# Transposed value products in two grouped attentions, with the inverse sums spread through memory

**Profiler page.** One profiled execution on the slowest core, in us unless ns is written; L12 is line 12 of the kernel. 1 busy time (PEld: TensorE's weight loads), 2 busy tenths in 40 slices (PEclk: granted clock), 3 DMA queues, 4 the chain that ended last, 5 costly groups with the idle time before them and its releaser, 6 DMA issues. The chain is left out here.

```text
span 2028.6 us, 29682 instructions
## 1 busy us (share of the span) xinstructions
PE 1818.5 (90%) x10637; PEld 1274.4 (63%) x10644; DVE 1228.1 (61%) x2690; ACT 827.8 (41%) x1739; POOL 235.7 (12%) x270
## 2 busy tenths in 40 slices
PE   5899999999999999995688883689999999998999
PEld 3566656866875884883355552546757667576776
DVE  4433357657657657666767776876575665755343
ACT  2222254345336336334666664544343343532222
POOL 1111121003003003002100002810000000000111
PEclk9899999999999999997899997989999999999999
DMA  6300020000000000002100003030000000000000
GB/s 242 147 1 0 1 74 1 1 11 1 1 1 11 1 1 1 1 1 93 74 2 12 1 2 156 1 121 1 1 11 1 11 1 1 0 1 1 1 1 21
DMA packets 11984, 51.39 MB, mean 25 GB/s; under 512 B 1856, under 2 KB 3136, under 8 KB 9280
## 3 DMA queue, kind: packets, MB, share of 16 engines
q1 hardware_dynamic: 11840, 49.49, 6.4%
HBM read 48.44 MB, written 1.05 MB: 24 GB/s over the span
## 5 line engine op out<-in xcount | busy, mean ns | idle before, releaser
L686 ACT ACTIVATE l1x_probs<-l1x_ps_s,l1x_small 128x640 f32<-128x640 f32 (+1 forms) x128 | 120.0, 938 | 282.2 <-DVE l1x_small L536 282.2
L534 DVE TENSOR_REDUCE l1x_small<-l1x_ps_s 128x1 f32<-128x640 f32 (+1 forms) x128 | 114.0, 891 | 110.5 <-PE l1x_ps_s L767 110.5
L790 PE MATMUL l1x_ps_o<-l1x_v,l1x_probsT 128*128 128x128 f32 x1408 | 178.0, 275 | 0.0
L686 ACT ACTIVATE l3x_probs<-l3x_masked,l3x_small 128x512 f32<-128x512 f32 x128 | 92.4, 722 | 199.1 <-DVE l3x_small L541 199.1
L790 PEld LDWEIGHTS l1x_ps_o<-l1x_v,l1x_probsT 128*128 128x128 f32 x1408 | 167.5, 192 | 1.4 <-issue 1.4
L541 DVE CUSTOM_DVE_ANT_0 l3x_masked<-l3x_ps_s,weights 128x512 f32<-128x512 f32 x128 | 88.2, 691 | 80.0 <-PE l3x_ps_s L764 80.0
L790 PE MATMUL l3x_ps_o<-l3x_v,l3x_probsT 128*128 128x128 f32 x1024 | 136.0, 276 | 0.0
L764 PE MATMUL l1x_ps_s<-l1x_kT,l1x_qT 128*128 128x512 f32 x256 | 133.8, 605 | 0.0
L764 PE MATMUL l3x_ps_s<-l3x_kT,l3x_qT 128*128 128x512 f32 x256 | 131.9, 597 | 0.0
L1143 PE MATMUL l0f_ps_u<-weights,l0f_xnT 128*128 128x512 f32 (+1 forms) x320 | 126.5, 539 | 0.0
L790 PEld LDWEIGHTS l3x_ps_o<-l3x_v,l3x_probsT 128*128 128x128 f32 x1024 | 124.5, 192 | 1.5 <-issue 1.4
(11 more groups left out here) (406 smaller groups left out, 3649.7 us busy)
## 6 DMA issues: line engine op xcount, KB each, us to landing
weights<-in_ctxT SPq DMA_DIRECT2D x10, 512.0 KB, 4.0
weights<-in_l0f_d SPq DMA_DIRECT2D x1, 2176.0 KB, 23.4
weights<-in_l0f_g SPq DMA_DIRECT2D x1, 2112.0 KB, 15.4
weights<-in_l0f_u SPq DMA_DIRECT2D x1, 2112.0 KB, 19.8
l0x_ctxT<-in_ctxT SPq DMA_DIRECT2D x4, 512.0 KB, 9.1
l0x_ctx<-in_ctx SPq DMA_DIRECT2D x4, 512.0 KB, 9.8
weights<-in_l1x_wq SPq DMA_DIRECT2D x1, 2048.0 KB, 11.4
weights<-in_l1x_wo SPq DMA_DIRECT2D x1, 2048.0 KB, 15.8
```

What stands on the lines that cost most here:

```text
L534: c = link(nc.vector.tensor_reduce(negmax[:, u:u + 1], ps_s[:, u % 2, 0:keys(j)], AX_X, ALU.max, negate=True))
L686: nc.scalar.activation(probs[:, u % 2, 0:keys(j)], src, ACT.Exp, bias=negmax[:, u:u + 1], scale=query_rs(u) if rope else -1.0, accum_out=r ...
L790: last = nc.tensor.matmul(ps_o[:, h, :], probsT[:, u % 2, k, :], v[:, k, g * HD:(g + 1) * HD], start=(k == 0), stop=(k == n - 1))
```

**Timings so far.**

- median of 3 executions: 2031.39 us (2029.32 to 2032.5)
- the profiled execution, its own time: 2030.79 us
- its span in the profile: 2028.6 us
- mean granted TensorE clock: 0.966 of full speed
- TensorE matmul busy: 1818.5 us (90%)
- VectorE busy: 1228.1 us (61%)
- ScalarE busy: 827.8 us (41%)
- GpSimd busy: 235.7 us (12%)
- moved by DMA: 51.39 MB, mean 25 GB/s

**Task.**

```python
# layer 1 (16 heads of 128, 4 key/value heads, each serving rep = 4 heads)
k_full = jnp.repeat(jnp.concatenate([k_ctx, k], axis=1), rep, axis=2)
v_full = jnp.repeat(jnp.concatenate([v_ctx, v], axis=1), rep, axis=2)
scores = jnp.einsum('blhd,bmhd->bhlm', q, k_full) * scale + mask
probs = jax.nn.softmax(scores, axis=-1)
out = jnp.einsum('bhlm,bmhd->blhd', probs, v_full)
return out.reshape(B, L, NUM_HEADS * HEAD_DIM) @ wo
...
# layer 3 (the same sizes of heads)
scores = jnp.einsum('bhsd,bhed->bhse', q, k) * scale
scores = scores + attention_mask[:, None, :, :]
probs = jax.nn.softmax(scores.astype(jnp.float32), axis=-1).astype(q.dtype)
out = jnp.einsum('bhse,bhed->bhsd', probs, v)
return out.transpose(0, 2, 1, 3).reshape(b, s, NH * HD) @ Wo
...
x = x + _L1_xattn_ref(_layernorm(x, axis=-1), ctx_2048, ...)
...
x = x + _L3_xattn_ref(_layernorm(x, axis=-1), ctx_2048, ...)
```

**Change tried.** The value product takes the values as the stationary operand and the transposed probabilities as the moving one, so that `ps_o` holds the heads already transposed, with the head dimension on the partitions and the queries along the free axis. The four head transposes on TensorE and the copy on ScalarE are gone. The factor of a query now stands along the free axis and has to be the same on all partitions: VectorE inverts the four sums of a group in a step ahead, SyncE stores the 128 x 4 numbers to a row in memory, waits for that, and loads the row onto all 128 partitions (2 KB each). VectorE multiplies `ps_o` by these factors, read with a stride of four, straight into `headsT`. The output product and the addition to the residual stand one loop step earlier.

```diff
--- before.py
+++ after.py
@@ -377,13 +377,15 @@
         raw, squares = sb("raw", [P, 3, REP, HD]), sb("squares", [P, 2, REP, HD])
         unit, turned = sb("unit", [P, 2, REP, HD]), sb("turned", [P, 2, REP, HD]) if rope else None
         probs, probsT = sb("probs", [P, 2, KT * P]), sb("probsT", [P, 2, KT, P])
-        heads, headsT = sb("heads", [P, 2, REP, HD]), sb("headsT", [P, 2, REP, P])
+        headsT = sb("headsT", [P, 2, REP, P])
+        rinv_all = sb("rinv_all", [P, 2, P * REP])
         kT = sb("kT", [P, NKV, KT * P])
         v = sb("v", [P, KT, NKV * HD])
         qT = sb("qT", [P, TB, NH, P])
         NU = TB * NKV
         U = TB * NH
         NG = U // REP
+        rinv_rows = nc.dram_tensor(f"{name}_rinv", (B * NG, P * REP), F32, kind="Internal").ap()
         ss = sb("ss", [P, KT + NU, REP])
         rs = sb("rs", [P, KT + NU, REP])
         negmax = sb("negmax", [P, U])
@@ -395,12 +397,12 @@
         setup, dve_chain = sem("setup"), sem("dve_chain")
         (ctx_loaded, xn_ready, xnT_psum, xnT_ready, proj_ready, proj_taken, squares_ready, turned_ready, var_ready,
          log_ready, rs_ready, unit_ready, unitT_psum, unitT_ready, scores_ready, max_ready, probs_ready,
-         probsT_psum, probsT_ready, av_done, heads_ready, headsT_psum, headsT_ready, y_ready, y_added) = (
+         probsT_psum, probsT_ready, av_done, rinv_ready, rinv_stored, rinv_spread, headsT_ready, y_ready, y_added) = (
             sem(n) for n in (
                 "ctx_loaded", "xn_ready", "xnT_psum", "xnT_ready", "proj_ready", "proj_taken", "squares_ready",
                 "turned_ready", "var_ready", "log_ready", "rs_ready", "unit_ready", "unitT_psum", "unitT_ready",
                 "scores_ready", "max_ready", "probs_ready", "probsT_psum", "probsT_ready", "av_done",
-                "heads_ready", "headsT_psum", "headsT_ready", "y_ready", "y_added"))
+                "rinv_ready", "rinv_stored", "rinv_spread", "headsT_ready", "y_ready", "y_added"))
         mv = shared_in["moments"]
         rstd, ln_ready, ln_vector, ln_scalar = layernorm_stats(nc, sb, sem, mv)
         take_moments, row_stats, moments_ready = row_moments(nc, sem, resid, *shared_in["next_moments"])
@@ -551,15 +553,21 @@
                 src = ps_t[:, 0:n * P] if rope else ps_t[:, u % 2 * 512:u % 2 * 512 + M]
                 nc.vector.tensor_copy(probsT[:, u % 2, 0:n, :].rearrange("p k q -> p (k q)"), src).then_inc(probsT_ready, 1)
 
+            def invert_sums(b, n):
+                lo, hi = n * REP, (n + 1) * REP
+                dve.wait_ge(probs_ready, b * U + hi)
+                if b:
+                    dve.wait_ge(rinv_stored, 16 * ((b - 1) * NG + n + 1))
+                nc.vector.reciprocal(rinv[:, lo:hi], rsum[:, lo:hi]).then_inc(rinv_ready, 1)
+
             def normalise_heads(b, n):
-                lo, hi = n * REP, (n + 1) * REP
-                dve.wait_ge(av_done, b * U + hi)
-                c = link(nc.vector.reciprocal(rinv[:, lo:hi], rsum[:, lo:hi]))
-                dve.wait_ge(dve_chain, c)
-                if b * NG + n >= 2:
-                    dve.wait_ge(headsT_psum, b * NG + n - 1)
-                nc.vector.tensor_tensor(heads[:, n % 2], ps_o[:],
-                                        rinv[:, lo:hi].unsqueeze(2).broadcast_to([P, REP, HD]), ALU.mult).then_inc(heads_ready, 1)
+                x = b * NG + n
+                dve.wait_ge(av_done, b * U + (n + 1) * REP)
+                dve.wait_ge(rinv_spread, 16 * (x + 1))
+                if x >= 2:
+                    dve.wait_ge(y_ready, x - 1)
+                nc.vector.tensor_tensor(headsT[:, n % 2], ps_o[:], rinv_all[:, n % 2].rearrange("p (q h) -> p h q", h=REP),
+                                        ALU.mult).then_inc(headsT_ready, 1)
 
             def add_output(b, n):
                 dve.wait_ge(y_ready, b * NG + n + 1)
@@ -573,10 +581,12 @@
                     maximum(b, u)
                 if 1 <= u <= U:
                     take_probsT(b, u - 1)
+                if u and u % REP == 0 and u // REP <= NG:
+                    invert_sums(b, u // REP - 1)
                 if u >= 5 and (u - 5) % REP == 0 and (u - 5) // REP < NG:
                     normalise_heads(b, (u - 5) // REP)
-                if u >= 7 and (u - 7) % REP == 0:
-                    add_output(b, (u - 7) // REP)
+                if u >= 6 and (u - 6) % REP == 0:
+                    add_output(b, (u - 6) // REP)
 
             normalise_rows(0)
             for b in range(B):
@@ -685,12 +695,6 @@
                     src = ps_s[:, u % 2, 0:keys(j)] if rope else masked[:, u % 2]
                     nc.scalar.activation(probs[:, u % 2, 0:keys(j)], src, ACT.Exp, bias=negmax[:, u:u + 1],
                                          scale=query_rs(u) if rope else -1.0, accum_out=rsum[:, u:u + 1]).then_inc(probs_ready, 1)
-                if u >= 6 and (u - 6) % REP == 0:
-                    n = b * NG + (u - 6) // REP
-                    act.wait_ge(headsT_psum, n + 1)
-                    if n >= 2:
-                        act.wait_ge(y_ready, n - 1)
-                    nc.scalar.copy(headsT[:, n % 2].rearrange("p h q -> p (h q)"), ps_m[:]).then_inc(headsT_ready, 1)
 
             for b in range(B):
                 for i in range(LEAD if b else 0, NP + 3):
@@ -784,24 +788,20 @@
                 x = b * U + u
                 pe.wait_ge(probsT_ready, x + 1)
                 if h == 0 and x >= REP:
-                    pe.wait_ge(heads_ready, x // REP)
+                    pe.wait_ge(headsT_ready, x // REP)
                 n = keys(j) // P
                 for k in range(n):
-                    last = nc.tensor.matmul(ps_o[:, h, :], probsT[:, u % 2, k, :], v[:, k, g * HD:(g + 1) * HD],
+                    last = nc.tensor.matmul(ps_o[:, h, :], v[:, k, g * HD:(g + 1) * HD], probsT[:, u % 2, k, :],
                                             start=(k == 0), stop=(k == n - 1))
                 last.then_inc(av_done, 1)
 
-            def transpose_heads(b, n):
+            def output(b, n):
                 x = b * NG + n
-                pe.wait_ge(heads_ready, x + 1)
+                pe.wait_ge(headsT_ready, x + 1)
                 if x:
                     pe.wait_ge(y_added, x)
-                for h in range(REP):
-                    last = nc.tensor.transpose(ps_m[:, h * P:(h + 1) * P], heads[:, n % 2, h, :], ident[:])
-                last.then_inc(headsT_psum, 1)
-
-            def output(b, n):
-                pe.wait_ge(headsT_ready, b * NG + n + 1)
+                if n == 0:
+                    pe.wait_ge(xnT_ready, b + 1)
                 g = n // TB
                 for h in range(REP):
                     last = nc.tensor.matmul(ps_m[:, 0:D], headsT[:, n % 2, h, :], wo[:, g * REP + h, :],
@@ -826,9 +826,7 @@
                 if 2 <= u < U + 2:
                     values(b, u - 2)
                 if u >= 6 and (u - 6) % REP == 0:
-                    transpose_heads(b, (u - 6) // REP)
-                if u >= 7 and (u - 7) % REP == 0:
-                    output(b, (u - 7) // REP)
+                    output(b, (u - 6) // REP)
 
             for b in range(B):
                 for i in range(LEAD if b else 0, NP + 3):
@@ -844,9 +842,18 @@
         def _(sp):
             clear_semaphores(sp, previous)
             shared_in["prefetch"](sp)
-            for b in range(1, B):
-                sp.wait_ge(proj_ready, (b - 1) * NP + 2 * KM)
-                sp.dma_start(ctxT[:], w["ctxT1"][:, :, b, :]).then_inc(ctx_loaded, 16)
+            for b in range(B):
+                if b + 1 < B:
+                    sp.wait_ge(proj_ready, b * NP + 2 * KM)
+                    sp.dma_start(ctxT[:], w["ctxT1"][:, :, b + 1, :]).then_inc(ctx_loaded, 16)
+                for n in range(NG):
+                    x = b * NG + n
+                    sp.wait_ge(rinv_ready, x + 1)
+                    sp.dma_start(rinv_rows[x].rearrange("(q h) -> q h", h=REP), rinv[:, n * REP:(n + 1) * REP]).then_inc(rinv_stored, 16)
+                    sp.wait_ge(rinv_stored, 16 * (x + 1))
+                    if x >= 2:
+                        sp.wait_ge(headsT_ready, x - 1)
+                    sp.dma_start(rinv_all[:, n % 2], rinv_rows[x:x + 1].broadcast_to([P, P * REP])).then_inc(rinv_spread, 16)
 
 
 def causal_attention(nc, w, resid, semaphores, shared_in):
```

**Effect.** New time over old: 1.1194, so slower.

The changed kernel took 2275.36 us (median of four executions, 2261.65 to 2283.19), the kernel before 2031.95 us in the same comparison. The ratio is 1.1194, with a 95% interval of 1.1144 to 1.1243: 12% slower, 243 us. The profiled execution has a span of 2269.8 us, and the mean granted TensorE clock fell from 0.966 to 0.927.

A forecast was written before the change was run, and what follows sets the result against it. TensorE was taken to set the pace in both grouped attentions. From 2031 us, 29 us of head transposes came off and 87 us of stalls were added: 2089, lowered to 2085 us for a possibly shorter fixed part; range 2045 to 2120.

The forecast's parts named there:

- The direction: Whole kernel: slower than before, chance 0.90, against 0.07 for faster and 0.03 for the same.
- the exchange itself is neutral: Value products of both grouped attentions: exchanged operands move 128 columns either way, so no difference.
- the gain from the head transposes: Four head transposes per group leave TensorE's stream, about 0.45 us each group; 64 groups remove 29 us.
- The trip of 5.2 us: Per group, inverted sums through memory: 2.3 us for the store, 2.8 for the load, 0.1 for the handover.
- the round trip just fits: Layer 1's attention: a unit costs TensorE about 3.9 us, leaving about 5.6 us for the trip, so no stall.
- The stall in layer 3's attention: About 3.0 us per group, as 2.2 us are free; about 29 of 32 groups not hidden, 87 us.

**Why the prediction was wrong.**

The main cause of the 243 us is the round trip through memory. Its 5.5 us are longer than what the order of the loop leaves, so VectorE and then TensorE stand still at nearly every group of both attentions, and TensorE comes out of most of the longer waits at half its clock. The measured times split the change into three parts. With constant factors in place of the two transfers the changed kernel took 2010.29 us, 21.7 less than before. With the transfers awaited but TensorE kept busy with filler products during the wait it took 2202.84 us, so the wait costs 193 us. As it is it takes 2275.36 us, so the half clock costs 73 us. -21.7 + 192.6 + 72.5 = 243.4 us. The border between the last two is not sharp. In the profiles TensorE's idle time grew by 171 us and the busy time of its products by 89 us, as the trip itself was 0.1 to 0.3 us longer beside the filler.

**The direction was right, and so was the way in which it comes about.** The prediction said that the value product finds its PSUM bank unreleased because VectorE waits for the factors. With the early inversion, the two transfers and the wait for them put into the kernel before, and nothing else changed, the time rose from 2032 to 2253.55 us.

**That the exchange itself is neutral held, and the gain from the head transposes was a little smaller than said.** It was put at 64 x 0.45 = 29 us; the kernel without transfers gained 21.7 us, with the longer multiplication in it. Its value products took 278 ns in layer 3's attention against 276 before.

**The trip of 5.2 us was nearly right by luck, as two errors cancelled.** It measured 5.5 us, but divided otherwise: 1.4 us for the store, where 2.3 had been estimated, and 3.8 to 3.9 us for the load, where 2.8 had been. The prediction saw transfers of 512 KB and 1 MB land after 4.0 and 3.9 us, and took most of that for a fixed cost. But the store of 2 KB, and a load of 8 KB in the same trace (1.5 us), show that less than half of it is fixed, and the broadcast load of 256 KB took nearly as long as the 512 KB did.

**The failed step for layer 1's attention: "the round trip just fits".** It was the slack that was wrong, not the trip. The prediction added up the busy times of the groups of products, with an estimate for the transposes and the causal part, and came to 3.9 us per unit and 5.6 us of slack. The timeline of the kernel before shows the true spacing in that attention:

```profile
565.49 0.95 DVE L552 COPY l1x_probsT<-l1x_ps_t 128x768 f32<-128x768 f32 x1
...
566.29 1.02 PE L764 MATMUL l1x_ps_s<-l1x_kT,l1x_qT 128*128 128x512 f32 x2
...
569.33 1.02 PE L764 MATMUL l1x_ps_s<-l1x_kT,l1x_qT 128*128 128x512 f32 x2
...
571.01 1.28 PE L790 MATMUL l1x_ps_o<-l1x_v,l1x_probsT 128*128 128x128 f32 x10
```

Scores start every 3.04 us. The products and transposes between two such starts have records of 3.84 us in all: each record reaches into the next one, so busy times of neighbouring groups overlap and must not be added. The copy ends at 566.44 and the value product that needs the bank starts at 571.01; less 0.2 us for the inversion and 0.7 to 0.8 for the multiplication and the handover, 3.6 us were free. A trip of 5.4 us and a multiplication 0.36 us longer exceed that by 2.2 us, and TensorE's 28 waits there measured 2.1 us each. With the filler in it, the attention took 78 us longer than without transfers, where the prediction had put nothing. The Trainium skill, in "Perfetto Trace Analysis", section "Identifying the Most-Contended Engine", says that the busy share of matmuls is not a good measure of how close a kernel is to its roofline, because pipelined instructions look smaller in the trace. That busy time misleads, this trace bears out, but to the other side: summed, the records came out larger than the time that passed, 3.84 against 3.04 us.

**The stall in layer 3's attention was about right, 3.0 us predicted and 3.3 measured.** With the filler this attention took 103 us longer than without transfers, where 87 had been predicted for the stall. There were 28 such waits, not 29, and another 12.1 us in front of the output products at the ends of the batches.

**The missing term: the clock.** The prediction priced a stall at its own length. In the changed kernel a wait of 3.30 us was followed by five microseconds at a granted clock of 0.50, in which a value product took 2.04 us for 1.06, the output product 3.62 for 1.90 and the next scores 1.33 for 1.02: 3.0 us more, nearly as much as the wait. It hit layer 3's attention most: a slow stretch followed 26 of its 28 waits, and the clock over it was 0.88. In layer 1's, whose waits were 2.1 us long on average, it followed 10 of 28, and the clock was 0.96. In the kernel before with the same trip put in, the scores and transposes met the slow clock instead of the output products, which took 62.9 us in layer 3's attention where the changed kernel's took 102.6. Whether the earlier output product made the loss larger is not shown, as the multiplication and the waits were shorter there too. The Trainium skill, in "TensorE: Matmul & The Clock Gate", section "HAM oscillation — how this bites in real kernels", describes a kernel whose waits for DMA send TensorE back to the lower clock in every turn of its loop; the trace agrees for nearly every group of layer 3's attention, with the 0.50 behind the 3.30 us, but not for most of layer 1's, and the filler that removed it gave back 73 us.

**The second missing term: the stride.** The prediction did not price the multiplication's new operand. Read with a stride of four f32 it took 1.05 us for 0.69, and it stands between the trip's end and TensorE's restart. With the factors read in order and everything else the same, the kernel took 2217.95 us, 57 us less, of which at most 64 x 0.36 = 23 us are the multiplication; the rest fits the clock that then stayed up in more of the groups. So this part lies within the 193 and 73 us above, not beside them. The Trainium skill, in "SBUF — State Buffer", section "Door 1: The DMA port swizzle", says that SBUF is read in lines of 16 bytes and that each access that crosses to a new line costs extra. By that rule every factor here, 16 bytes from the last, opens a new line, and the trace agrees (1049 ns against 692). The same section of the Trainium skill gives four f32 as how far one can stride for free; a stride of exactly four was not free here.

Without the 78 us in layer 1 and the 73 us of the clock the time would have been 2125 us, still 5 us above the range's upper end of 2120. What stays open is why the load took 3.9 us behind a store of its row and 3.1 us in the kernel where the store was made once, and what decides whether a given wait is followed by the half clock.

**What to carry to other kernels.**

Before moving a small vector through memory inside a loop, measure the slack on the timeline from start to start, for every place where the loop runs; never from summed busy times, which overlap. A stall of TensorE is not only its own length: look at the granted clock behind it and at what stands in that stretch. Here waits of about 3 us nearly doubled their price in most groups, and about a third of the waits of 2 us paid too. And a gain (here 22 us from dropped transposes) can be had only if the value that it needs instead is asked for early enough.

**What the runs showed of the hardware.**

- The transfers cost nothing that shows: with 128 of them running but not awaited the kernel took 2008.23 us, without them 2010.29 us.
- The half clock does not follow every wait alike. In layer 1's attention a wait of 1.88 us and one of 3.16 us were followed by full speed, one of 2.00 us and one of 3.17 us by 0.66 over the next five microseconds, so the length of the single wait does not settle it alone. Making one instruction of VectorE 0.36 us shorter took 57 us off the whole kernel, the larger part of them in products that met the slow clock less often.
- A store of 2 KB from 128 partitions landed in 1.4 us, a load of 8 KB in 1.5 us; a load of one 2 KB row onto 128 partitions took 3.8 to 3.9 us behind it, 3.1 to 3.2 us alone.
